# An output stage that begins group by group, among the last graph's steps

## The diff under test

The stage's loop (`Fori`) is replaced by straight code, one call `quad(v)` for each step v. The main loop ends after period 67. What periods 68 to 70 did is written in `last_periods` of each engine, with calls of `quad` between its steps. The waits for all 64 graphs become waits for the group's own four, and the PSUM banks of the first groups get waits for their last use in the main part; which banks the groups use is changed as well. ScalarE's table for logarithms is loaded at the call of `last_phase_scalar`, which stands ahead of `last_periods`. SyncE's part is only written out.

```diff
--- before.py
+++ after.py
@@ -59,6 +59,7 @@
 NE = N + 1
 LAG = 3
 LEAD = 4
+LAST_FULL = B + LEAD
 HE = 2 * FH
 
 TILES = 16
@@ -360,48 +361,42 @@
 
 
 
-        hidden = [X0, X1, GL[0], GL[1]]
-        outs = [X2, T, E[0], E[1]]
-
-        def in_last_phase(engine, period):
-            for turn in range(2):
-                for u in range(4):
-                    period(turn, u)
-            with engine.Fori(2, QUADS // 4) as turn:
-                for u in range(4):
-                    period(turn, u)
-            for u in range(5):
-                period(QUADS // 4, u)
-
-        def fours_of(turn, u):
-            return (Item(turn, u - k, 4, QUADS) for k in range(6))
+        hidden = [X0, X1, GL[0], X2]
+        outs = [E[0], E[1], GL[1], T]
+
+        def fours_of(v):
+            return (Item(v // 4, v % 4 - k, 4, QUADS) for k in range(6))
 
         def last_phase_sync(sp):
-            def period(turn, u):
-                a, b, c, d, e, f = fours_of(turn, u)
+            def quad(v):
+                a, b, c, d, e, f = fours_of(v)
                 if f.there():
                     source = fin[:, f.slot4, :].rearrange("p (g f) -> p g f", g=QUAD)
-                    if f.static:
-                        first = QUAD * (4 * f.turn + f.offset)
-                        to = out[first:first + QUAD]
-                    else:
-                        to = out[bass.ds(QUAD * 4 * f.turn + QUAD * f.offset, QUAD)]
+                    first = QUAD * (4 * f.turn + f.offset)
+                    to = out[first:first + QUAD]
                     wait(sp, s_by, f.count(plus=1))
                     sp.dma_start(to.rearrange("g n f -> n g f"), source).then_inc(s_store[f.slot4], 16)
 
-            in_last_phase(sp, period)
+            for v in range(QUADS + 5):
+                quad(v)
             for k in range(4):
                 sp.wait_ge(s_store[k], 16 + 16 * QUADS // 4)
 
         def last_phase_tensor(pe):
             mm = nc.tensor.matmul
-            pe.wait_ge(s_nrC, B)
-            pe.wait_ge(s_e2, 2 * B)
-
-            def period(turn, u):
-                a, b, c, d, e, f = fours_of(turn, u)
+            hidden_free = [(s_sm0, B), (s_part1, B), (s_x3, B - 1), (s_lk2, B)]
+            outs_free = [(s_e2, 2 * B - 1), (s_e2, 2 * B), (s_x3, B), (s_nrC, B)]
+
+            def quad(v):
+                a, b, c, d, e, f = fours_of(v)
                 if a.there():
 
+                    wait(pe, s_nrC, a.count(4, 4))
+                    if a.count() < 4:
+                        free, value = hidden_free[a.slot4]
+                        pe.wait_ge(free, value)
+                    if a.count() == 1:
+                        pe.wait_ge(s_ngx, B)
                     four_graphs = near[:, a.columns(QUAD * NE)].rearrange("p (g n) -> p g n", g=QUAD)
                     into = hidden[a.slot4][:, :].rearrange("p (g n) -> p g n", g=QUAD)
                     mm(into, out1[:, 0, :], four_graphs[:, :, 0:N], start=True, stop=False)
@@ -409,19 +404,22 @@
                         .then_inc(s_bz, 1)
                 if c.there():
                     wait(pe, s_bmx, c.count(plus=1))
+                    if c.count() < 4:
+                        free, value = outs_free[c.slot4]
+                        pe.wait_ge(free, value)
                     for g in range(QUAD):
                         ins = mm(outs[c.slot4][:, g * F:(g + 1) * F], ssp[:, c.slot4, g * N:(g + 1) * N], ow2s[:, :],
                                  start=True, stop=True)
                     ins.then_inc(s_bo, 1)
 
-            in_last_phase(pe, period)
+            return quad
 
         def last_phase_scalar(act):
             A = nc.scalar.activation
             nc.scalar.preload_act_table_set("natural_log_exp_and_others")
 
-            def period(turn, u):
-                a, b, c, d, e, f = fours_of(turn, u)
+            def quad(v):
+                a, b, c, d, e, f = fours_of(v)
 
                 def normed(groups):
                     for g in groups:
@@ -448,14 +446,12 @@
                 if f.there():
                     normed((2, 3)).then_inc(s_by, 1)
 
-            in_last_phase(act, period)
+            return quad
 
         def last_phase_vector(dve):
             V = nc.vector
-            dve.wait_ge(s_x3, B)
-
-            def period(turn, u):
-                a, b, c, d, e, f = fours_of(turn, u)
+            def quad(v):
+                a, b, c, d, e, f = fours_of(v)
                 if c.there():
 
                     wait(dve, s_bl, c.count(plus=1))
@@ -482,16 +478,16 @@
                         ins = V.bn_aggr(mom[:, d.slot4, g, 6:8], mom[:, d.slot4, g, 0:6])
                     ins.then_inc(s_bv, 1)
 
-            in_last_phase(dve, period)
+            return quad
 
         def last_phase_pool(pool):
             G = nc.gpsimd
-            pool.wait_ge(s_x3, B)
-
-            def period(turn, u):
-                a, b, c, d, e, f = fours_of(turn, u)
+            def quad(v):
+                a, b, c, d, e, f = fours_of(v)
                 if b.there():
 
+                    wait(pool, s_x3, b.count(4, 4))
+                    wait(pool, s_nrC, b.count(4, 4))
                     kept = x3_all[:, b.columns(QUAD * F)].rearrange("p (g f) -> p g f", g=QUAD)
                     G.tensor_tensor(kept, kept, bcast(rowb[:, :].rearrange("p (k f) -> p k f", k=1), [N, QUAD, F]),
                                     ALU.add).then_inc(s_xr, 1)
@@ -503,7 +499,7 @@
                     G.tensor_tensor(mom[:, d.slot4, :, 9], mom[:, d.slot4, :, 8], halves[:, :], ALU.pow)\
                         .then_inc(s_brd, 1)
 
-            in_last_phase(pool, period)
+            return quad
 
 
 
@@ -902,7 +898,7 @@
                     (w2f[:, :], fw2), (win[:, :], w_in2f), (ow1s[:, :], ow1)]
 
         def in_main_loop(period):
-            for u in range(-1, B + LAST_STAGE):
+            for u in range(-1, LAST_FULL):
                 period(u)
 
         def at(u, lag):
@@ -1201,8 +1197,23 @@
                 output_row(u)
 
             turn_weights0()
+            def last_periods():
+                transpose_probs(at(LAST_FULL, 5), 1)
+                near3(at(LAST_FULL, 7))
+                quad(0)
+                attend2(at(LAST_FULL, 5))
+                quad(1)
+                turn_back2(at(LAST_FULL, 5))
+                near3(at(LAST_FULL + 1, 7))
+                quad(2)
+                quad(3)
+                near3(at(LAST_FULL + 2, 7))
+                for v in range(4, QUADS + 5):
+                    quad(v)
+
             in_main_loop(period)
-            last_phase_tensor(pe)
+            quad = last_phase_tensor(pe)
+            last_periods()
             sum_verdict(pe)
             where_needed(pe, general_tensor)
 
@@ -1386,8 +1397,22 @@
                 exps(at(u, 4), 1)
                 tiles(u, 7)
 
+            def last_periods():
+                copy_probs(at(LAST_FULL, 5), 1)
+                copy_near3(at(LAST_FULL, 7))
+                quad(1)
+                copy_attended2(at(LAST_FULL, 5))
+                relu_attended2(at(LAST_FULL, 5))
+                quad(2)
+                copy_near3(at(LAST_FULL + 1, 7))
+                quad(3)
+                copy_near3(at(LAST_FULL + 2, 7))
+                for v in range(4, QUADS + 5):
+                    quad(v)
+
             in_main_loop(period)
-            last_phase_scalar(act)
+            quad = last_phase_scalar(act)
+            last_periods()
             where_needed(act, general_scalar)
 
 
@@ -1742,8 +1767,23 @@
                 mixed1(at(u, 1))
 
             weights0_ready()
+            def last_periods():
+                variance2(at(LAST_FULL, 6), LAST_FULL)
+                normed_three(LAST_FULL)
+                leaky2(at(LAST_FULL, 5))
+                normed2(at(LAST_FULL, 5))
+                add2(at(LAST_FULL, 5))
+                stats2(at(LAST_FULL, 5))
+                variance2(at(LAST_FULL + 1, 6), LAST_FULL + 1)
+                quad(2)
+                normed_three(LAST_FULL + 1)
+                quad(3)
+                for v in range(4, QUADS + 5):
+                    quad(v)
+
             in_main_loop(period)
-            last_phase_vector(dve)
+            quad = last_phase_vector(dve)
+            last_periods()
             find_verdict(dve)
             where_needed(dve, general_vector)
 
@@ -1815,8 +1855,21 @@
                 mask(at(u, LAG))
                 rstd_three(u)
 
+            def last_periods():
+                shifted_three(LAST_FULL)
+                rstd_three(LAST_FULL)
+                quad(0)
+                quad(1)
+                shifted_three(LAST_FULL + 1)
+                rstd_three(LAST_FULL + 1)
+                quad(2)
+                quad(3)
+                for v in range(4, QUADS + 5):
+                    quad(v)
+
             in_main_loop(period)
-            last_phase_pool(pool)
+            quad = last_phase_pool(pool)
+            last_periods()
```

## What the kernel has to compute

```python
x = _layernorm(x + _L0_gnn_ref(x, adj, ...), axis=-1)
x = _layernorm(x + _L1_gnn_ref(x, adj, ...), axis=-1)
x = _layernorm(x + _L2_gnn_ref(x, adj, ...), axis=-1)   # pairwise attention, 8 heads
x = _layernorm(x + _L3_gnn_ref(x, adj, ...), axis=-1)

# in _L3_gnn_ref: agg is the sum over neighbours, weighted by a filter of adj
agg = jnp.einsum('bjf,bijf->bif', y, W)
out = ssp(agg @ ow1 + ob1) @ ow2 + ob2                  # ssp(x) = softplus(x) - log 2
```

## Baseline

| | before |
|---|---|
| time, median of 3 runs | 1101.05 us (1100.59 to 1102.15) |
| the profiled execution: its own time | 1100.45 us |
| the profiled execution: span | 1098.7 us |
| busy PE / PEld | 1042.0 / 533.3 us |
| busy DVE | 1014.9 us |
| busy ACT | 1031.3 us |
| busy POOL | 998.3 us |
| chain that ended last | ACT 66%, issue 17%, PE 3%, DVE 3% |

### Profiler output for the unedited kernel

One profiled execution on the slowest core, in us unless ns is written; L12 is line 12 of the kernel. 1 busy time (PEld: TensorE's weight loads), 2 busy tenths in 40 slices (PEclk: granted clock), 3 DMA queues, 4 the chain that ended last, 5 costly groups with the idle time before them and its releaser, 6 DMA issues.

```text
span 1098.7 us, 25710 instructions
## 1 busy us (share of the span) xinstructions
PE 1042.0 (95%) x8474; PEld 533.3 (49%) x8474; DVE 1014.9 (92%) x2435; ACT 1031.3 (94%) x2810; POOL 998.3 (91%) x834
## 2 busy tenths in 40 slices
PE   4599999999999999999999999999999999999794
PEld 3445545555455554555545555445554454543352
DVE  4489999999999999999999999999999999998396
ACT  2489999999999999999999999999999999999597
POOL 1399999999999999999999999999999999999475
PEclk9999999999999999999999999999999999999897
DMA  2000000000000000000000000000000000000013
GB/s 51 3 10 11 11 11 7 11 11 11 11 6 12 11 11 10 7 11 10 11 12 6 11 11 11 12 6 11 11 11 11 7 10 9 2 2 1 1 58 97
DMA packets 29807, 14.86 MB, mean 14 GB/s; under 512 B 3927, under 2 KB 29676, under 8 KB 29676
## 3 DMA queue, kind: packets, MB, share of 16 engines
q1 hardware_dynamic: 29676, 13.20, 4.2%
HBM read 9.00 MB, written 4.19 MB: 12 GB/s over the span
## 4 chain that ended last, share of the span: by engine, by line
ACT 66%; issue 17%; PE 3%; DVE 3%; POOL 1%; ACTq 0%; DVEq 0%; POOLq 0%
ACT Z L1248 17%; ACT Z L1246 12%; ACT prob L1257 11%; ACT pT L1266 5%; ACT turned L1274 3%; ACT sT L1346 2%; ACT exp L1301 2%; ACT nbr L1334 2%; ACT gl L1314 1%; ACT gx L1315 1%; ACT x12T L1282 1%; ACT tanh L1294 1%; POOL Z L1770 1%; ACT relu L1352 1%; ACT near L1359 1%
## 5 line engine op out<-in xcount | busy, mean ns | idle before, releaser
L1770 POOL TENSOR_TENSOR Z<-gl,gx 128x896 f32<-128x896 f32 x512 | 845.9, 1684 | 12.1 <-ACT gr L1316 11.5
L1531 DVE TENSOR_TENSOR Z<-bank,gx 128x1024 f32<-128x1024 f32 x512 | 608.0, 1210 | 0.0
L1248 ACT ACTIVATE Z<-Z 128x896 f32<-128x896 f32 x512 | 518.5, 1013 | 4.6 <-POOL Z L1770 4.6
L1037 PE MATMUL bank<-Z,ssum 128*32 128x512 f32 x4096 | 480.7, 597 | 2.7 <-issue 1.8
L1246 ACT ACTIVATE Z<-gl,gr 128x128 f32<-128x128 f32 x512 | 238.8, 466 | 0.0
L1037 PEld LDWEIGHTS bank<-Z,ssum 128*32 128x32 f32 x4096 | 126.0, 111 | 225.9 <-issue 186.2
L1257 ACT ACTIVATE prob<-bank,negmax 128x128 f32<-128x128 f32 x512 | 152.5, 431 | 0.0
L1048 PE MATMUL bank<-gl,slin 128*128 128x512 f32 x256 | 131.4, 595 | 0.0
L1266 ACT ACTIVATE pT<-bank 128x512 f32<-128x512 f32 x128 | 88.0, 687 | 2.0 <-PE bank L1066 2.0
L1540 DVE TENSOR_REDUCE negmax<-bank 128x4 f32<-128x512 f32 x128 | 87.2, 681 | 1.2 <-PE bank L1051 1.2
L1066 PE MATMUL bank<-ident,prob 128*128 128x128 f32 x512 | 77.5, 274 | 2.4 <-ACT prob L1257 2.3
(11 more groups left out here) (192 smaller groups left out, 1714.4 us busy)
## 6 DMA issues: line engine op xcount, KB each, us to landing
xin<-x_dram SPq DMA_DIRECT2D x64, 64.0 KB, 2.0
adj_a<-adj_dram SPq DMA_DIRECT2D x64, 64.0 KB, 1.8
out_dram<-Z SPq DMA_DIRECT2D x16, 256.0 KB, 2.3
vec<-L_gnn_w_attn_dram SPq DMA_DIRECT2D x8, 0.1 KB, 1.6
ident<-ident_dram SPq DMA_DIRECT2D x1, 64.0 KB, 2.0
w0x<-L_gnn_W_dram SPq DMA_DIRECT2D x1, 64.0 KB, 2.0
vec<-L_gnn_a_dram SPq DMA_DIRECT2D x4, 0.5 KB, 2.1
w1x<-L_gnn_W_dram SPq DMA_DIRECT2D x1, 64.0 KB, 1.9
```

The costliest lines, as they stand in the source:

```text
L1037: last = mm(E[half][32 * c:32 * c + 32, :], ssum[:, t, :], Z[:, half, t, c::4, :], start=(t == 0), stop=False, skip_group_check=True)
L1248: A(Z[:, half, t, last:TILES, :], Z[:, half, t, last:TILES, :], ACT.Relu).then_inc(s_za, 1)
L1531: V.tensor_tensor(Z[:, half, t, 0:count, :], bcast(GL[g.slot2][:, 0:N].rearrange("p (a j) -> p a j", a=1), [F, count, N]), bcast(minus_gr, ...
L1770: G.tensor_tensor(Z[:, half, t, first:TILES, :], bcast(gl[:, g.slot2:g.slot2 + 1, :], [F, TILES - first, N]), bcast(minus_gr, [F, TILES - ...
```

## Expected

The prediction took ScalarE to bound the output stage: its fifth group starts 4.3 us earlier, carried to the end unchanged, less 0.3 us allowed for the falling clock, giving 1097.0 us, range 1095.0 to 1099.2.

## Measured

About level: a run takes 0.38% less time than it did.

| | before | with the change |
|---|---|---|
| time, median | 1101.09 us (6 runs, 1100.59 to 1102.15) | 1097.2 us (6 runs, 1095.87 to 1098.14) |
| ratio to before | | 0.9962, 95% interval 0.9949 to 0.9975 |
| the profiled execution: its own time / span | 1100.45 / 1098.7 us | 1096.48 / 1094.7 us |
| busy PE / DVE / ACT / POOL | 1042.0 / 1014.9 / 1031.3 / 998.3 us | 1039.9 / 1014.5 / 1030.8 / 998.4 us |

A forecast was written before the change was run, and what follows sets the result against it.

The forecast's parts named there:

- ScalarE sets the end: Output stage: ScalarE hardly idles from 1047.84 us on, so its fifth group's start counts, near 1043.5 instead of 1047.84 us.
- carried to the end unchanged: After ScalarE's fifth group starts: its 4.3 us earlier start reaches the kernel's end in full.
- The early table load: ScalarE, before the copy of the last probabilities: the load of 1.28 us now stands there and costs about 0.5 us.
- The first hidden layer: TensorE, before the attention matmuls: the first group's two overlapping pairs of passes, 1.02 us each, cost about 1.7 us.
- The copy of the attention result: ScalarE, in the last graph's chain: the copy at 1029.24 us moves to about 1032.6.
- the last graph's rows: In the last graph's chain: its rows come 3.3 us later.
- the copy of its neighbour sums: ScalarE, last graph: copied near 1041.3 us, because TensorE must first serve two groups' output products.
- the filled gaps: Last graph's chain: first groups fill its gaps, ScalarE does three before the sums' copy, the fifth starts 4.3 us earlier.
- a falling clock: TensorE's granted clock: 0.3 us allowed for it still falling.

## Afterwards

### Why the prediction was right, and where its terms were off

**The outcome and its main cause.** The forecast was 1097.0 us, in a range of 1095.0 to 1099.2; 1097.2 us was measured, against 1101.09 before. The time fell because the output stage's first groups now run while the last graph's chain leaves ScalarE and TensorE idle. The stage takes graphs in groups of four. From the end of the main loop's last exponentials to the start of ScalarE's fifth group it takes 17.35 us instead of 21.62, and from there to the end of the span 50.77 us instead of 50.86. With everything of the change kept but the interleaving, the kernel took 1101.19 us, a ratio to before of 0.9995 (0.9986 to 1.0004).

**ScalarE sets the end.** The prediction took the start of ScalarE's fifth group as the number that counts, since ScalarE works without a gap behind it. It put this start at 1043.5 us, 17.3 us after the exponentials, and 17.35 us was measured. This step held, and so did "carried to the end unchanged": over the six profiles the distance from the exponentials to this start runs from 16.06 to 23.31 us, and the rest from there to the end only from 50.66 to 50.86. ScalarE was busy for all of 1047.84 to 1085.10 us before and of 1043.93 to 1081.10 with the change; after that only its last norms wait for VectorE, 0.21, 0.61 and 0.21 us in both.

**The early table load** was to cost about 0.5 us. The copy behind it began 0.60 us after the transposes it waits for had ended (1027.89 against 1027.29 us), where it had been 0.03 us: 0.57 us. The Trainium skill's page "ScalarE: Activation LUTs" (What ACT_TABLE_LOAD costs) measures about 1283 ns for a load, and the trace agrees with 1.28 us. It adds a drain of about 1380 ns for each switch; the trace does not show one here, since the next activation starts 1.30 us after the load did.

**The first hidden layer** was to hold back the attention matmuls by 1.7 us. It held TensorE for 2.94 us, because the granted clock fell to its lower level (1.2 of 2.4 GHz, 0.50 from 1030 to 1032 us) in the middle of it: one pair of passes took 1.91 us that takes 1.02 at full clock. In the run that only moved the last graph's sums forward in TensorE's queue the clock stayed up and the layer took 1.81 us. So the term was mis-sized by the clock, for which the prediction allowed 0.3 us and which took 1.13. The copy of the attention result and the last graph's rows came 0.9 us later than predicted.

**That this did not show at the end** is partly luck. From the last graph's rows to the copy of its neighbour sums the prediction implied 4.1 us, and it took 3.4 (1041.84 - 1038.46): TensorE had begun the first group's output product at 1037.81 us, before the rows came. The copy came 0.2 us later than predicted, counted from the exponentials, not 0.9.

**The clock was counted only as a loss, and it is part of the gain.** The prediction named the filled gaps as the only source of its 4.3 us and set 0.3 us aside for a falling clock. Here its account was incomplete: its sum took the first groups' passes at full clock, and so held a gain from the clock without naming it. The kernel before paid for the lower clock: its first hidden layer ran there, with ScalarE waiting (passes of 2.07 and 1.75 us that take 1.02 at full clock). Without the interleaving, but with useless matmuls that held the granted clock at 1.00, the kernel took 1099.46 us, 0.9979 of before (0.9969 to 0.9988), and the fifth group came 2.54 us sooner than in the same kernel without them (19.19 against 21.73 us). With the interleaving and a full clock, in the run that also moved the last graph's sums forward, it came after 16.06 us, 3.13 us less, of which 0.16 us belong to the moved sums.

So of the change's 4.27 us about 3.0 come from filled idle time, and 2.54 - 1.13 - 0.11, about 1.3, from the clock (the 0.11 us is what the change without interleaving lost against before). The terms add up by their making, and each rests on one profile. By the times the held clock is worth the step from 0.9995 to 0.9979, about 1.8 us instead of 2.54, so the split is an estimate that is good to about a microsecond. That the clock alone does not bring the gain stands in the times of the two kernels whose clock stayed up in the profile: 0.9947 (0.9932 to 0.9962) with the interleaving, 0.9979 (0.9969 to 0.9988) without. The interval of the change itself, 0.9949 to 0.9975, still touches that of the held clock. The page "TensorE: Matmul & The Clock Gate" of the Trainium skill (What's actually happening) says that "the default state is throttled, and activity releases the throttle". The run with added matmuls agrees: the granted clock was 1.00 from 1030 to 1040 us where it was 0.68 without them.

**TensorE's part alone is no gain.** With two hidden layers early on TensorE and nothing early on the other engines the kernel took 1101.12 us, 0.9996 of before: ScalarE no longer waited for the first layer, but the last graph's sums were copied 13.67 us after the exponentials, where the order with all groups behind had them after 9.12 us. With the change they came later still, after 15.26 us (1041.84 - 1026.58), but by then ScalarE had done three groups. The delay of the last graph pays only where ScalarE uses it. This profile is of an execution of 1103.08 us, 2 us over its kernel's median, with the clock down twice, so its distances are long and TensorE's early start at full clock stays untested.

**The wait that looks largest** after the change, ScalarE's 2.47 us for the last graph's sums, is worth little. With the sums moved forward in TensorE's queue their copy came 2.40 us sooner, the fourth group 0.86 and the fifth 0.16 us. ScalarE then waited 1.44 and 0.60 us for hidden layers instead: at this place TensorE's queue as a whole sets the pace. Of this kernel's 1095.83 us against 1097.2, the clear part in the profiles is the clock in the first hidden layer, 1.13 us; the two profiled executions themselves took 1096.3 and 1096.48 us, since the one with the sums moved reached the exponentials 1.20 us later. The interval of its ratio, 0.9932 to 0.9962, overlaps that of the change, 0.9949 to 0.9975.

**What stays open.** Whether the clock falls in the change's first hidden layer in every execution was not traced. The mean granted clock of whole executions points to most of them: 0.991 or 0.992 in five of the change's six (0.992 in the profiled one, where it fell), against 0.993 in all four with the sums moved (in whose profile it did not). Why it fell in one profile and not in the other is open: in both, TensorE stood idle for 1.72 and then 1.30 us just before this layer. The change with the clock held up by added matmuls was not tried.

### What to carry to other kernels

Where a last item passes alone through a chain of short steps before a stage that one engine bounds, find the first moment from which this engine has no gap, and judge every reordering by how far it moves that moment; a delay of the chain itself costs only what it adds to that moment (here the last graph's sums came 15.26 us after the exponentials instead of 9.12, and the kernel was faster). TensorE's clock also fell in the thin chain, just before the next stage's first matmuls (granted 0.50 from 1034 to 1038 us in the kernel before), so price filled time and clock separately. A wait that a trace shows on the bounding engine is worth only what remains when the next wait behind it is counted: 0.16 of 2.47 us here.

### What the runs showed of the hardware that was not expected

Seven matmuls whose result nobody reads made a kernel faster: 1099.46 us with them against 1101.19 without, measured beside the kernel before at 1101.9 and 1101.7 us (ratios 0.9979, 0.9969 to 0.9988, and 0.9995, 0.9986 to 1.0004). Two hidden layers made early and not followed by more matmuls did not keep the clock: after 3.61 us without one, the next three groups of passes took 1.91, 1.91 and 1.92 us, where such groups take 1.02, 1.02 and 1.05 us at full clock.
